# The downward weights' transposes moved into batch 0's expert stage, and batch 0's norms, router and scores reordered

### Which function is being tuned?

```python
# 1. attention, 16 heads of 16; q, k and v rounded to fp8 values by a scale over the whole tensor
scores = q8 @ k8.T * (q_scale * k_scale) / sqrt(16)
x = layernorm(x + (softmax(scores) @ v8 * v_scale) @ W_out + b_out)
# 2. an adjacency from the context, added to x
sim = mean over 4 heads of (ctx Wq.T) (ctx Wk.T).T
A = sigmoid(sim) * (sim >= the 76th largest of the row)
x = layernorm(x + (1 - gamma) * x + gamma * (A + A.T) / 2)
# 3. 8 experts of width 128, the best 2 of each token, and a shared one of width 256
w, i = softmax(top_k(x @ gate_w.T, 2))
routed = sum_e comb[t, e] * ((silu(x @ w_gate[e].T) * (x @ w_up[e].T)) @ w_down[e].T)
x = layernorm(x + routed + sigmoid(x @ se_gate_w.T) * shared(x))
```

### What was edited?

The five groups of downward transposes leave batch 0's key scores and go into f = 1, 2 and 3 of its expert stage (two, two and one), through the banks ST0 and ST1; in their old place TensorE runs one idle product for each head. VectorE's adjacency(0), rounders(1, 2) and two row maxima move behind heads_out(0); norm2(0) goes ahead of the rounders of batch 2; the rounds of eight of batch 1 are spread anew about the router and hidden(0, 0). TensorE's query scores 13 to 15 of batch 1 come in one piece ahead of the projection, key scores and idle products are set anew, and ScalarE takes tokens_out(0) and router_tanh(0) sooner.

```diff
--- before.py
+++ after.py
@@ -210,6 +210,9 @@
         plan(("mT", 0, 1), "AV0")
         plan(("mT", 1, 0), "AV1")
         for b in range(B):
+            if b == 2:
+                for n in range(NWG, NWT):
+                    plan(("wt", n), ("ST0", "ST1")[n % 2])
             if b != 1:
                 plan(("mT", b, 0), "ST0")
             for h in range(NH):
@@ -233,8 +236,6 @@
             for name in ("avt", "aT", "op", "x2t", "rt", "cT"):
                 plan((name, b, 0) if name == "avt" else (name, b), "AV1")
 
-        for n in range(NWG, NWT):
-            plan(("wt", n), ("MG", "MU")[n % 2])
         plan(("gw",), "MU")
         plan(("avt", 0, 1), "MG")
         plan(("at", 0), "MG")
@@ -705,17 +706,9 @@
             maxima_out(0, 0)
             exponentials(0, 0, 6)
             maxima_out(0, 1)
-            exponentials(0, 6, 8)
-            weights_out(NWG)
-            exponentials(0, 8, 10)
-            weights_out(NWG + 1)
-            exponentials(0, 10, 12)
-            weights_out(NWG + 2)
+            exponentials(0, 6, 12)
             attended(0, 0)
-            exponentials(0, 12, 14)
-            weights_out(NWG + 3)
-            exponentials(0, 14, NH)
-            weights_out(NWG + 4)
+            exponentials(0, 12, NH)
             gates_out()
             scale_qkv(1, 2)
             attended(0, 1)
@@ -731,19 +724,19 @@
                 if b == 0:
                     exponentials(1, 0, 2)
                     attention_across(0)
-                    exponentials(1, 2, 5)
+                    exponentials(1, 2, 4)
                     maxima_out(1, 1)
-                    exponentials(1, 5, 8)
+                    exponentials(1, 4, 8)
                     tanh_sim(1)
                     scale_qkv(2, 2)
                     exponentials(1, 8, 10)
                     weigh_sim(1)
+                    tokens_out(0)
                     exponentials(1, 10, 12)
                     attended(1, 0)
-                    tokens_out(0)
-                    exponentials(1, 12, 15)
+                    exponentials(1, 12, 13)
                     router_tanh(0)
-                    exponentials(1, 15, NH)
+                    exponentials(1, 13, NH)
                     silus(0, 0)
                     weights_of_tokens(0)
                     attended(1, 1)
@@ -777,6 +770,9 @@
                         for n in range(NWG * (f - 1) // (NP2 - 1), NWG * f // (NP2 - 1)):
                             high_weights(n)
                     silus(b, f)
+                    if b == 0 and f < NP2 - 1:
+                        for n in ((0, 1), (2, 3), (4,))[f - 1]:
+                            weights_out(NWG + n)
                     if b >= 1 and f <= QT:
                         norm_out(b - 1, f - 1)
                     if b + 2 == B and f == 1:
@@ -1074,9 +1070,6 @@
             split_maxima(1, 0)
             row_maxima(1, 9, 11)
             topk_rounds(0, 9, ROUNDS)
-            adjacency(0)
-            rounders(1, 2)
-            row_maxima(1, 11, 13)
 
             for b in range(B):
                 nxt, second, before = b + 1 < B, b + 2 < B, b > 0
@@ -1085,14 +1078,16 @@
                 cuts = (0, 0, 5) if b == 0 else (0, 3, 5) if second else (0, 4, 6)
                 if b == 0:
                     heads_out(0)
-                    row_maxima(1, 13, NSF)
+                    adjacency(0)
+                    rounders(1, 2)
+                    row_maxima(1, 11, NSF)
                     split_maxima(1, 1)
                     residual1(0)
                     adjacency_sum(0)
                     residual2(0)
+                    norm2(0)
                     rounders_of_queries_and_keys(2)
-                    norm2(0)
-                    topk_rounds(1, 0, 2)
+                    topk_rounds(1, 0, 1)
                 else:
                     if nxt:
                         heads_out(b)
@@ -1116,13 +1111,15 @@
                 if before:
                     experts_out(b - 1, 0)
                 found = router_scores(b)
+                if b == 0:
+                    topk_rounds(1, 1, 3)
                 router_weights(b, found)
                 if before:
                     experts_out(b - 1, 1)
                 if second:
                     rounders(b + 2, 2)
                 if b == 0:
-                    topk_rounds(1, 2, cuts[2])
+                    topk_rounds(1, 3, 4)
                 if nxt and not second:
                     heads_out(b + 1)
 
@@ -1132,6 +1129,8 @@
                         if f == 2 or f == 4:
                             split_maxima(b + 2, f // 4)
                     hidden(b, f)
+                    if b == 0 and f == 0:
+                        topk_rounds(1, 4, cuts[2])
                     if second:
                         row_maxima(b + 2, cuts_s[2 * f + 1], cuts_s[2 * f + 2])
                     elif nxt and f == 0:
@@ -1423,8 +1422,7 @@
             for h in range(AHEAD, NH):
                 key_scores(0, h)
                 query_scores(1, h - AHEAD + 1, h - AHEAD + 2)
-                if h % 2 == 1:
-                    weights_across(NWG + (h - AHEAD) // 2)
+                keep_running(1, "MG")
                 if h % 4 == 3:
                     attend(0, h // 4 - 1)
             pe.wait_ge(ld_gw, 32)
@@ -1441,33 +1439,37 @@
             def first_batch():
 
                 heads_across(0)
-                query_scores(1, NSF - 3, NSF - 1)
                 read_out(pe, ("gw",))
                 scores_kept_busy(0, 2)
                 attention_across(0)
-                query_scores(1, NSF - 1, NSF)
-                scores_kept_busy(2, 3)
+                query_scores(1, NSF - 3, NSF)
+                scores_kept_busy(2, 4)
                 project(0)
-                scores_kept_busy(3, 5)
+                scores_kept_busy(4, 5)
+                maxima_across(1, 1)
                 adjacency_transposes(0)
+                scores_kept_busy(5, 6)
                 attend(1, 0)
-                maxima_across(1, 1)
-                scores_kept_busy(5, 8)
+                scores_kept_busy(6, 10)
                 attend(1, 1)
-                scores_kept_busy(8, 12)
+                scores_kept_busy(10, 12)
                 tokens_across(0)
+                keep_running(2, "MU")
+                route(0)
                 key_scores(1, 12)
-                route(0)
                 key_scores(1, 13)
                 experts_in(0, 0, "g", wgT, wghigh, wglow)
                 key_scores(1, 14)
+                key_scores(1, 15)
                 attend(1, 2)
-                key_scores(1, 15)
                 route_across(0)
                 experts_in(0, 0, "u", wuT, wuhigh, wulow)
                 attend(1, 3)
                 query_scores(2, cuts_first[1], cuts_first[2])
                 for f in range(1, NP2):
+                    if f < NP2 - 1:
+                        for n in ((0, 1), (2, 3), (4,))[f - 1]:
+                            weights_across(NWG + n)
                     experts_in(0, f, "g", wgT, wghigh, wglow)
                     query_scores(2, cuts_first[2 * f], cuts_first[2 * f + 1])
                     experts_in(0, f, "u", wuT, wuhigh, wulow)
```

### Where does the old version spend its time?

How to read it: one execution, slowest core, us unless ns; L and a number is a source line. 1 busy time by engine, 2 the same in 40 slices (tenths; PEclk the granted TensorE clock), 3 DMA queues, 4 the chain that set the end, 5 groups by cost and what they waited for, 6 DMA issues and landing times.

```text
span 241.0 us, 4069 instructions
## 1 busy us (share of the span) xinstructions
PE 219.3 (91%) x1373; PEld 159.2 (66%) x1382; DVE 186.5 (77%) x568; ACT 120.5 (50%) x213; POOL 94.7 (39%) x99
## 2 busy tenths in 40 slices
PE   7999997879987798899899999998998999999991
PEld 2554674735554365677665777776566999889980
DVE  5199689999978939999989679999986778572123
ACT  2444356789886926014877356369554220213100
POOL 8400028649041904422461254359552065121621
PEclk9999999999999979999999999999999999999997
DMA  4799100000000012300001023000000600006001
GB/s 139 249 356 287 50 8 16 23 0 3 0 3 0 7 31 61 150 0 3 1 16 31 3 85 157 3 0 1 3 0 2 220 22 4 0 2 241 3 0 44
DMA packets 12207, 13.39 MB, mean 56 GB/s; under 512 B 2445, under 2 KB 11418, under 8 KB 11674
## 3 DMA queue, kind: packets, MB, share of 16 engines
q1 hardware_dynamic: 12186, 13.13, 17.3%
HBM read 11.18 MB, written 1.09 MB: 51 GB/s over the span
## 4 chain that ended last, share of the span: by engine, by line
PE 44%; DVE 5%; ACT 4%; issue 3%; POOLq 0%; POOL 0%; ACTq 0%; DVEq 0%
PE MU L1320 10%; PE MG L1320 9%; PE MU L1333 4%; PE MG L1333 4%; PE AV L1277 3%; PE SA L1333 3%; PE ST L1262 3%; ACT wgu_expo_silu L637 2%; PE AV L1302 2%; PE AV L1157 2%; PE SA L1243 2%; DVE negm L899 1%; PE SA L1157 1%; PE AV L1353 1%; DVE work L824 0%
## 5 line engine op out<-in xcount | busy, mean ns | idle before, releaser
L637 ACT ACTIVATE wgu_expo_silu<-ST,cexp 128x512 f32<-128x512 f32 x64 | 40.5, 687 | 13.5 <-PE ST L1262 13.5
L472 POOL TENSOR_TENSOR wd_hid<-hid,cb 128x512 f32<-128x512 f32 x20 | 25.4, 1288 | 46.2 <-DMA cb<-comb_dram 25.0
L899 DVE TENSOR_REDUCE negm<-SA 128x2 f32<-128x512 f32 x64 | 41.1, 685 | 1.3 <-remote 1.1
L665 ACT ACTIVATE wgu_expo_silu<-MG 128x512 f32<-128x512 f32 x20 | 12.0, 598 | 45.7 <-PE MG L1320 45.7
L419 POOL TENSOR_TENSOR qs<-qs,qm 128x512 f32<-128x512 f32 x11 | 14.0, 1277 | 47.4 <-DVE qm L870 44.4
L449 POOL TENSOR_TENSOR rstd<-vare,halfneg 128x2 f32<-128x2 f32 (+1 forms) x16 | 10.8, 677 | 45.2 <-DVE vare L924 45.2
L1262 PE MATMUL ST<-qx,kmask 128*128 128x256 bf16 x128 | 23.4, 275 | 5.2 <-ACT wgu_expo_silu L637 3.1
L819 DVE MAX8 top<-work 128x8 f32<-128x256 f32 x72 | 26.8, 414 | 0.0
L977 DVE TENSOR_TENSOR hid<-MU,wgu_expo_silu 128x512 f32<-128x512 f32 x20 | 13.8, 690 | 15.6 <-PE MU L1320 13.4
L824 DVE MATCH_REPLACE8 work<-top,work 128x256 f32<-128x256 f32 x64 | 25.7, 410 | 0.0
L1243 PE MATMUL SA<-kmask,qx 128*128 128x512 bf16 x56 | 20.0, 381 | 3.2 <-DVE negm L899 2.6
(11 more groups left out here) (215 smaller groups left out, 483.2 us busy)
## 6 DMA issues: line engine op xcount, KB each, us to landing
cb<-comb_dram SPq DMA_DIRECT2D x4, 1152.0 KB, 5.8
x_sb<-in_x_dram SPq DMA_DIRECT2D x2, 512.0 KB, 4.9
wgu_expo_silu<-in_L_ffn_w_gate_dram SPq DMA_DIRECT2D x1, 1024.0 KB, 8.8
wgu_expo_silu<-in_L_ffn_w_up_dram SPq DMA_DIRECT2D x1, 1024.0 KB, 8.0
wd_hid<-in_L_ffn_w_down_dram SPq DMA_DIRECT2D x2, 512.0 KB, 5.9
out_dram<-yo SPq DMA_DIRECT2D x8, 128.0 KB, 1.7
wqkv_avT_attn<-in_L_attn_W_qkv_dram SPq DMA_DIRECT2D x1, 512.0 KB, 5.0
kmask<-k SPq DMA_DIRECT2D x32, 16.0 KB, 1.8
```

Source lines behind the costliest of these rows:

```text
L472: pool.tensor_tensor(hid[:, 2 * f:2 * f + 2, :], hid1[:, n % RING, :, :], weight, ALU.mult).then_inc(hid_done, 1)
L637: release(act.activation(expo[:, h % ER, :, :], src[:, :].rearrange("p (t s) -> p t s", t=QT), ACT.Exp, scale=cexp[:, 0:1]), ("st", b, h))
L899: release(dve.tensor_reduce(negm[:, t, h:h + 2], src[:, :].rearrange("p (h s) -> p h s", h=2), AX.X, ALU.max, negate=True), ("s", b, i))
```

### How fast was the old version?

| | before |
|---|---|
| median of 3 runs | 240.2 us (240.05 to 242.86) |
| the profiled execution's own time; its span | 242.81 us; 241.0 us |
| PE, DVE, ACT, POOL busy, share of the span | 91%, 77%, 50%, 39% |
| PE, DVE, ACT busy in 60 to 66 us | 5.84, 5.82, 5.20 us |
| PE, DVE, ACT busy in 84 to 90 us | 6.00, 2.38, 1.76 us, granted clock 0.72 |
| PE, DVE, ACT busy in 96 to 102 us | 4.93, 6.00, 0.34 us |
| PE, DVE, ACT busy in 102 to 110 us | 7.69, 7.93, 1.19 us |
| one row maximum (DVE L899, 128x512), mean | 685 ns |
| one MAX8 (L819), one MATCH_REPLACE8 (L824), mean | 414 ns, 410 ns |
| POOL's weighting of one pair of hidden blocks (L472), mean | 1288 ns |

### Faster or slower?

The kernel now needs 1.1% more time.

| | before | after |
|---|---|---|
| median | 241.51 us of 4 runs (240.05 to 242.86) | 244.31 us of 4 runs (244.09 to 245.35) |
| after / before | | 1.0107, 95% interval 1.006 to 1.0154 |
| the profiled execution: time, span | 242.81 us, 241.0 us | 244.09 us, 242.3 us |

The changed kernel is about 1.1% slower, inside 2% and clear of the measurement's uncertainty. Executions of one kernel differ here by up to 1.3% (of the kernel before, 240.0 to 243.2 us over all sessions), and the profiled one of before is one of its longer ones. The prediction started from 240.2 us, the median of the first three runs; a fourth took 242.82 us and moved the median to 241.51 us.

The account below looks back on a forecast made before the run. The prediction took VectorE's fixed work plus its lost time to bound batch 0's expert stage. From 240.2 us, terms of -3.4, -1.3 and +2.4 us were summed to -2.3 us, giving 238.0 us, range 235.8 to 240.4.

Parts of the forecast that it names:

- VectorE's fixed work sets the end of the stage: Batch 0's expert stage from about 90 us: VectorE never idle, 6.00 of 6.00 us, TensorE waiting; only VectorE's lost time counts.
- 7.7 us stood before: VectorE's losses before: 0.50 heads, 1.41 first residual, 3.44 tanh, about 2.0 second norm, 0.3 us second residual.
- About 2.4 us of new idle time at the heads: About 3 us of VectorE work goes behind the heads, which come some 0.5 us sooner: +2.4 us.
- The wait at the residual stays near 1.4 us: Ahead of the first residual: query scores now ahead of the projection wait for row maxima, so no change from 1.41 us.
- The tanh wait of 3.44 us filled with two rounds: At batch 0's router: two rounds of eight fill VectorE's wait for the tanh, -3.4 us.
- the norm at 0.74 us: Second norm, put ahead of the rounding: no longer slowed, only a 0.7 us wait for POOL remains, -1.3 us.
- POOL would be quiet beside the norm: Second norm, 2.77 us beside POOL's rounding of batch 2: put ahead of it, its instructions run without POOL beside them.
- The clock: First gate block of the expert stage: 3.57 us at lowered clock against 1.89; if it holds, the gain hides behind VectorE.
- The transposes in TensorE's slack: Expert stage: 2.6 us of downward transposes land in slack of about 1 us in 6; may give back some tenths.
- The strongest way to the other side: Query scores hold the projection until about 74 us, TensorE's clock falls, TensorE becomes the stage's limit: about 241 us.

### Why was the prediction wrong?

The prediction said 238.0 us, faster by 2.3 us, with 240.4 us as the upper end; measured were 244.31 us, slower by 1.1%. That the kernel before is at 241.51 us by four runs, and not at 240.2 us, is 1.3 us of the miss; the sign of the change was forecast wrong as well.

The main cause of the loss is the new order at the heads. With that order alone put back the kernel took 241.84 us against 244.31 us. VectorE's adjacency, rounders and first row maxima, which filled its time while the heads were still on their way, now stand between the heads and the first residual, and the projection is queued on TensorE behind query scores that wait for those row maxima. From the heads to the first residual it takes 7.79 us in place of 4.97 us. VectorE was busy with this work up to 73.46 us, so the residual could not have come before that, whenever the projection ran; 4.97 us behind the heads it would have come at 72.10 us. By this estimate at least 1.36 us of the 2.8 us lie in VectorE's own queue, and at most 1.46 us in the projection held behind the scores. The two were put back together and not one by one.

Two things follow the residual: the norms and the router, and the rounding of batch 2 with the DMAs that move its keys and queries. The keys' moves were issued 3.48 us later (85.48 against 82.00 us), and batch 2's first query scores could not run before 95.15 us. From there TensorE had 19.63 us of work without a gap up to the heads of batch 1. With the old order back these scores ran at 92.98 us and the heads again followed 19.63 us later, 2.17 us sooner.

Step by step:

- That VectorE's fixed work sets the end of the stage, so that only its idle time counts: this step failed. It was true of the kernel before. After the change TensorE has no gap from 90.46 to 114.78 us and VectorE waits for it. The traces can be summed as the prediction did: VectorE's losses in the changed kernel are 3.31 (heads) + 1.46 (first residual) + 0.31 (second) + 0.82 (norm) + 1.55 (router operations slowed by POOL) + 1.62 (first hidden block) + 0.87 us (the next three) = 9.94 us, where 7.7 us stood before and 5.4 us were forecast. The difference is 2.24 us. Less the 0.26 us by which the heads came sooner without the transposes it is 1.98 us, the loss of the traces from an early projection, which both kernels share, to batch 1's heads. The terms put at nothing, 1.55, 1.62 and 0.87 us, are together 4.04 us of the 4.5 us that the forecast sum was short. But these are waits for others; the sum could not be known from VectorE's queue alone.
- About 2.4 us of new idle time at the heads (3 us of work, less 0.5 us by which the heads would come sooner): right in kind and near in size. The wait went from 0.50 to 3.31 us, 2.8 us, and the heads came 0.26 us sooner. It was booked once, as idle time of VectorE. It is a delay of 2.8 us in a chain that others hang on.
- The wait at the residual stays near 1.4 us: 1.46 us, right, and it misled. That a wait keeps its length says nothing of when it ends. It ended 1.92 us later (74.92 against 73.00 us).
- The tanh wait of 3.44 us filled with two rounds, and the norm at 0.74 us (2.77 us before): both happened, and the gain did not arrive. With only the old order at the heads put back both stayed, and the kernel took 241.84 us against 241.19 us of the kernel before in the same session, ratio 1.0027 (0.9986 to 1.0069), so no gain is left of them that can be measured. The rounds stand ahead of the router's weights, which so started at 89.74 us against 89.59 us. And with the rounds put behind the weights, the weights came 2.1 us sooner and the kernel was slower still, 246.11 us, as TensorE then stood for 3.87 us at batch 2's query scores, waiting for the DMA.
- That POOL would be quiet beside the norm: right. Its rounding moved on to the router instead. The two small differences took 1.11 us (0.23 us before) and the cast 0.84 us (0.17 us before), 1.55 us in all. The Trainium skill, in "SBUF — State Buffer", section "Who interferes with whom", says that VectorE and GpSimd share one pair of ports, and that between a GpSimd instruction and a VectorE instruction that wants the shared pair the first has it to its end while the other stands. The trace agrees: POOL's instructions, of 1.27 us each, had started first, and the differences and the cast ended 0.09 and 0.03 us after POOL's did. Not all that VectorE runs beside POOL is slowed: the MAX8 and MATCH_REPLACE8 there kept their 0.75 us a pair and 0.41 us.
- The clock: the gate block did run at full clock (1.89 us against 3.57 us), but the up block behind TensorE's 2.65 us wait did not (3.31 us). Eleven idle products in that wait gave it back its clock and gave the kernel nothing (244.43 us): the scores behind it waited 1.28 us for the DMA.
- The transposes in TensorE's slack, "some tenths": right for the kernel before, where moved alone they gave 242.84 against 242.3 us, ratio 1.0026 (0.9986 to 1.0067), and 0.37 us between the traces. But the slack was there because VectorE was the limit. In the changed kernel TensorE has none, and with the transposes taken out of it again the way from batch 2's scores to batch 1's heads is 18.31 us in place of 19.63 us; that run's median, 244.18 us, does not show it.
- The strongest way to the other side named the right place, query scores that hold the projection, and the right limit, TensorE. It was priced at about 241 us, 3 us too little; the moves of batch 2, which follow the same residual, were not in the reckoning.

Left open is how the 3.48 us of the moves' delay would share out in time between the heads' order (1.92 us in the trace) and the norm ahead of the rounders (1.56 us); the second was not run alone. The heads came 0.9 us sooner in the changed kernel's trace: 0.64 us of that was there at 23 us, in code that both kernels share, and 0.26 us is the transposes' (with them put back it is gone). Open is also what the kernel before does in its shortest executions. 12 of 36 took 240.0 to 240.3 us, none of the kernels with any part of the change took less than 241.34 us, and the one trace of the kernel before is of an execution of 242.81 us. So a cost of about 1 us that the medians do not resolve may be left even with the old order at the heads.

### What carries over to other kernels?

An engine's idle time is only worth filling with work that nobody waits for behind it: here about 3 us of work moved from ahead of a link to behind it lengthened the chain by 2.8 us, although the idle time before the link seemed to pay for it. When two engines share a stage, add up both queues, and ask of each late result who else starts from it; here the second taker was a row of DMAs, issued 10 us before their data was used. Slack of one engine is worth what it seems only while another is the limit: by the traces the same transposes made the way to batch 1's heads 0.6 us longer in the kernel before and 1.3 us in the changed one. A gain that vanishes may have run into the next wait, and putting the freed work into that wait (here batch 2's scores one block later, 246.11 to 243.51 us) shows whether it did.

### What did the runs show of the hardware?

- The same wait of about 1.5 us ahead of the projection was followed by full clock in the changed kernel's profiled execution (1.89 us) and by a lowered one in those of two others with the same order in this stretch (2.35 and 3.32 us). Behind waits of 2.65 and 3.87 us the next long block was slow (3.31 and 3.44 us), behind one of 0.85 us it was not (1.89 us). A short wait is no surety: in the kernel before the gate block was slow (3.57 us, granted clock 0.50) with waits of 0.64 and 0.79 us ahead of it. The Trainium skill, in "TensorE: Matmul & The Clock Gate", section "HAM oscillation — how this bites in real kernels", tells of blocks that start at half clock behind a wait for a DMA; the 3.87 us wait for the queries agrees as to the loss, but not at once: the scores and transposes right behind it still had a granted clock of 1.00, and it was 0.50 from about 96.5 us, 1.2 us after TensorE ran again.
- Data moved within the core by a DMA could be used 1.84 to 1.85 us after the last move's start on the queue, in five traces alike (93.30 to 95.15, 91.13 to 92.98, 93.48 to 95.33, 95.28 to 97.13, 93.89 to 95.73 us). The last move is 8 KB; at the 197 GB/s that the queue's DMAs reached in 96 to 102 us that would be about 0.04 us (an estimate), so what was waited for is a delay and not the transfer. In these traces it was a floor under the scores.
- A VectorE instruction on six numbers a partition took 1.25 us beside POOL's rounding, in the kernel with the rounds put back, and 0.16 us without it. POOL's instruction beside it took 1.32 us and had started 0.10 us earlier, and both ended within 0.03 us of each other.
